# Layer 0 of a graph network: VectorE adds the count products from PSUM without ScalarE's copies

## The edit

The bf16 staging tile and ScalarE's two copies for each count product go. VectorE reads each product from its two PSUM banks, with one addition for each bank, straight into the ring; the next product waits for those additions. The counts of a quad now stand at three places of a slot, one each, on TensorE and on VectorE, and the one-hot tiles for a count three ahead are made right behind each addition.

```diff
@@ -49,7 +49,6 @@
 WIDE = 128
 TYPES = 3
 MSGS = 3
-STAGES = 4
 COUNT_HOTS = 3
 SEG_RING = 1024
 ACT_HOTS = 3
@@ -169,7 +168,7 @@
                   "msg": MSGS * GC * (D + 2), "hot": MSGS * GC * WIDE,
                   "type_off": ACT_HOTS * made_w // 2, "vec": 2 * D, "work": WORK0 * D}
         seg_w = {"seg_ring": SEG_RING + WIDE, "types_i": TYPES * made_w, "vT": 2 * D,
-                 "staged": STAGES * KEYS // 2, "lo_hot": COUNT_HOTS * P // 2, "key_hot": COUNT_HOTS * KEYS // 2}
+                 "lo_hot": COUNT_HOTS * P // 2, "key_hot": COUNT_HOTS * KEYS // 2}
         WORK1 = 5
         late_w = {"h_res": NB * D, "rows": RING * GC * D,
                   "count_tile": ATILES * HTILE * PASS_COLS // 2}
@@ -1301,8 +1300,8 @@
 
             def counts_at(position):
 
-                quad = [i for i in range(ND if first else 0) if i * NG // ND == position // 2]
-                return quad[-1:] if position % 2 else quad[:-1]
+                quad = [i for i in range(ND if first else 0) if i * NG // ND == position // 3]
+                return quad[position % 3:position % 3 + 1]
 
             halves = ((0, HT0), (HT0, TPW))
 
@@ -1403,11 +1402,10 @@
                         reached = (dst_below(GW * w) // P) - SEG_RING // P
                         assert reached < 0 or start[order.index(min(reached, NB - 1))] + 1 < last_quad(w) + TURN
 
-                    staged = lent_seg("staged").bitcast(BF16).rearrange("p (r t w) -> p r t w", r=STAGES, t=TPW)
                     seg_ring = lent_seg("seg_ring", 2)
                     ring_at = base_cur[0:1, :].bitcast(I32)
-                    s_count_hot, s_count, s_staged, s_counted, s_zeroed, s_type_last = (
-                        lsem(n) for n in ("s_count_hot", "s_count", "s_staged", "s_counted", "s_zeroed", "s_type_last"))
+                    s_count_hot, s_count, s_counted, s_zeroed, s_type_last = (
+                        lsem(n) for n in ("s_count_hot", "s_count", "s_counted", "s_zeroed", "s_type_last"))
                     s_count_out = [lsem(f"s_count_out{i}") for i in range(LAPS)]
                     s_folded = lsem("s_folded")
                     s_rdeg, s_ddst, s_vT, s_vT_cp, s_o = (
@@ -1556,7 +1554,7 @@
                             if first and s + TYPES + 1 < NG:
                                 load_types(s + TYPES + 1)
                             if first:
-                                for i in counts_at(2 * s - 4) + counts_at(2 * s - 3):
+                                for i in [i for third in range(3) for i in counts_at(3 * (s - 1) + third)]:
                                     for k in stores_behind(i):
                                         store_counts(k)
                             else:
@@ -1647,16 +1645,6 @@
                                 act.copy(window_sum[:, w % 2, 0:sum_cols],
                                          seg_bank[w % 2][:, 0:sum_cols]).then_inc(s_evac, 1)
 
-                        def stage_count(i):
-
-                            act.wait_ge(s_count, i + 1)
-                            if i >= STAGES:
-                                act.wait_ge(s_counted, i - STAGES + 1)
-                            for h, (lo, hi) in enumerate(halves):
-                                last = act.copy(staged[:, i % STAGES, lo:hi, :].rearrange("p t w -> p (t w)"),
-                                                bank[2 + h][:, 0:(hi - lo) * KEY_W])
-                            last.then_inc(s_staged, 1)
-
                         def sqrt_var(b):
                             act.wait_ge(s_var, b + 1)
                             act.activation(rstd[:, 1, b:b + 1], rstd[:, 0, b:b + 1], ACT.Sqrt).then_inc(s_std, 1)
@@ -1668,12 +1656,8 @@
                         for s in range(slots):
                             if first:
                                 evacuate(s)
-                                for i in counts_at(2 * s - 1):
-                                    stage_count(i)
                                 if s + 2 < NG:
                                     type_offs(s + 2)
-                                for i in counts_at(2 * s):
-                                    stage_count(i)
                                 for b in at(s, 2):
                                     act.wait_ge(s_vT, b + 1)
                                     if b >= 2:
@@ -1796,6 +1780,11 @@
                             dve.tensor_scalar(key_hot[:, slot, :], iota_key[:, :], src_dst_key[:, i:i + 1], None,
                                               ALU.is_equal).then_inc(s_count_hot, 1)
 
+                        def next_hots(i):
+
+                            if i + COUNT_HOTS < ND:
+                                count_hots(i + COUNT_HOTS)
+
                         def count_add(i):
 
                             for k in range(LAPS, STORES):
@@ -1808,11 +1797,14 @@
                             if cleared:
                                 dve.wait_ge(s_zeroed, cleared)
                             at_col = dve.value_load(chunk_at[0:1, i:i + 1], min_val=0, max_val=(COUNT_RING - 1) * HTILE)
-                            dve.wait_ge(s_staged, i + 1)
+                            dve.wait_ge(s_count, i + 1)
                             if i:
                                 dve.wait_ge(s_counted, i)
-                            cols = count_ring[:, :, bass.ds(at_col, KEY_W)]
-                            dve.tensor_tensor(cols, cols, staged[:, i % STAGES, :, :], ALU.add).then_inc(s_counted, 1)
+                            for h, (lo, hi) in enumerate(halves):
+                                cols = count_ring[:, lo:hi, bass.ds(at_col, KEY_W)]
+                                product = bank[2 + h][:, 0:(hi - lo) * KEY_W].rearrange("p (t w) -> p t w", w=KEY_W)
+                                last = dve.tensor_tensor(cols, cols, product, ALU.add)
+                            last.then_inc(s_counted, 1)
                             for k in stores_behind(i):
                                 if k >= LAPS and k % LAPS == 0:
                                     fold = count_ring[:, :, 0:KEY_W]
@@ -1911,7 +1903,7 @@
                                               ALU.subtract, ALU.mult).then_inc(s_ready, 1)
 
                         if first:
-                            for i in counts_at(0) + counts_at(1):
+                            for i in range(COUNT_HOTS):
                                 count_hots(i)
                             for g in range(min(2, NG)):
                                 type_last(g)
@@ -1930,25 +1922,27 @@
                                     degrees(b)
                                 if s < NG:
                                     message(s, 1)
-                                for i in counts_at(2 * s - 2):
+                                for i in counts_at(3 * s):
                                     count_add(i)
                                 for b in at(s, 3):
                                     give(b)
-                                for i in counts_at(2 * s + 2):
-                                    count_hots(i)
+                                for i in counts_at(3 * s):
+                                    next_hots(i)
                                 if s < NG:
                                     message(s, 2)
+                                for i in counts_at(3 * s + 1):
+                                    count_add(i)
+                                    next_hots(i)
                                 if s < NG:
                                     message(s, 3)
                                     window_hots(s)
                                 for b in at(s, 1):
                                     take(b)
+                                for i in counts_at(3 * s + 2):
+                                    count_add(i)
+                                    next_hots(i)
                                 if s + 2 < NG:
                                     type_last(s + 2)
-                                for i in counts_at(2 * s - 1):
-                                    count_add(i)
-                                for i in counts_at(2 * s + 3):
-                                    count_hots(i)
                                 for w in turned_at(s):
                                     add_window(w)
                                 for b in at(s, 3):
@@ -2036,7 +2030,7 @@
 
                             pe.wait_ge(s_count_hot, i + 1)
                             if i:
-                                pe.wait_ge(s_staged, i)
+                                pe.wait_ge(s_counted, i)
                             for h, (lo, hi) in enumerate(halves):
                                 last = pe.matmul(bank[2 + h][:, 0:(hi - lo) * KEY_W], lo_hot[:, i % COUNT_HOTS, :],
                                                  key_hot[:, i % COUNT_HOTS, lo * KEY_W:hi * KEY_W], start=True, stop=True)
@@ -2127,10 +2121,12 @@
                             if first:
                                 if s < NG:
```

(6 more changed lines are left out.)

## The program it belongs to

```python
edge_index = jnp.stack([src, dst])
x = _layernorm(x + L0(x, edge_index, edge_type_500, ...))   # layer 0
x = _layernorm(x + L1(x, edge_index, ...))                  # three mean-aggregating layers

# layer 0, cut down
m = clifford_linear(h_src * r_uv, msg_w, msg_b)             # h_src = h[src], r_uv = relation_emb[edge_type]
m = m * sigmoid(r_uv @ gate_w.T + gate_b) * norm            # norm from the degrees of src and dst
h_out = clifford_linear(h + segment_sum(m, dst), upd_w, upd_b)

# the other layers, three times
mean_nb = segment_sum(x[src], dst) / max(deg, 1)
out = mean_nb @ Wl.T + bl + x @ Wr.T
```

## Where the time went without the edit

| what | value |
|---|---|
| time, median of 3 | 3710.68 us (3704.81 to 3717.78) |
| the profiled execution's own time | 3711.72 us |
| its span, first to last instruction | 3709.6 us |
| granted TensorE clock, mean | 0.921 of full speed |
| busy over the span: TensorE matmul, VectorE, ScalarE, GpSimd | 3067.6, 2510.7, 2338.8, 2157.1 us |

### Profiler output for the unedited kernel

The page is one execution under the profiler, slowest core; times in us unless marked ns, Lnnn a source line. Parts: engine busy times, 40 slices in busy tenths (PEclk is TensorE's granted clock), DMA queues, the critical chain, the costliest instruction groups (busy, mean ns, idle before and its releaser), DMA issues. The chain is left out here.

```text
span 3709.6 us, 55957 instructions
## 1 busy us (share of the span) xinstructions
PE 3067.6 (83%) x17027; PEld 2599.4 (70%) x17027; DVE 2510.7 (68%) x5700; ACT 2338.8 (63%) x4157; POOL 2157.1 (58%) x1993
## 2 busy tenths in 40 slices
PE   5467778878878788778859999969999977999985
PEld 4456666767766676667648888857888876777774
DVE  7857777877777777777746566555556654666676
ACT  1056666666666666666638778747777756777761
POOL 5266666766656666666536556556555555555551
PEclk6579999999999999999979999989999988999998
DMA  4245554545544555555456556547556537555552
GB/s 126 79 126 136 137 149 133 151 129 141 143 130 130 146 144 140 145 141 142 120 187 207 175 182 190 158 155 225 178 180 183 179 108 246 187 185 181 182 157 78
DMA packets 345442, 575.72 MB, mean 155 GB/s; under 512 B 44709, under 2 KB 242678, under 8 KB 345142
## 3 DMA queue, kind: packets, MB, share of 16 engines
q1 hardware_dynamic: 249753, 316.82, 27.7%
q0 software_dynamic: 91872, 252.80, 24.6%
q10 hardware_dynamic: 3517, 2.48, 0.2%
HBM read 487.13 MB, written 84.78 MB: 154 GB/s over the span
## 5 line engine op out<-in xcount | busy, mean ns | idle before, releaser
L1485 POOL DMA_INDIRECT rows_arena<-table_h,src_idx x936 | 997.9, 1066 | 801.1 <-DVE row_pairs L1827 455.6
L1485 POOL DMA_INDIRECT rows_arena<-table_scaled_x,src_idx x782 | 886.6, 1134 | 553.1 <-DVEq L1761 308.8
L2055 PE MATMUL bank<-wide_counts,h_pairs 128*128 128x512 f32 (+1 forms) x4704 | 1083.3, 385 | 103.4 <-ACT wide_counts L1635 68.6
L2055 PEld LDWEIGHTS bank<-wide_counts,h_pairs 128*128 128x128 f32 x4704 | 850.7, 193 | 279.1 <-issue 87.2
L1992 PE MATMUL bank<-rel_pairs,ftype_hot 125*128 125x258 f32 x4688 | 755.8, 311 | 51.1 <-ACT ftype_hot L1613 51.1
L1835 DVE TENSOR_TENSOR h_pairs<-rows_arena,h_pairs 128x512 fp32r<-128x512 f32 x600 | 400.2, 682 | 479.9 <-ACT h_pairs L1632 328.1
L1992 PEld LDWEIGHTS bank<-rel_pairs,ftype_hot 125*128 125x128 f32 x4688 | 664.2, 203 | 84.5 <-ACT ftype_hot L1613 51.3
L1635 ACT CAST wide_counts<-rows_arena 128x1024 fp32r<-128x1024 bf16 (+1 forms) x600 | 634.7, 1058 | 16.7 <-DMA rows_arena<-edge_counts 15.8
L1632 ACT CAST h_pairs<-rows_arena 128x512 fp32r<-128x512 f32 x600 | 367.6, 613 | 363.2 <-PE bank L2055 211.4
L1656 ACT CAST rows_arena<-bank 128x448 bf16<-128x448 f32 (+1 forms) x940 | 426.7, 505 | 260.5 <-remote 83.3
L2041 PE MATMUL bank<-rows_arena 128*128 128x448 bf16 (+1 forms) x940 | 257.7, 357 | 314.2 <-ACT rows_arena L1656 232.6
(11 more groups left out here) (186 smaller groups left out, 3269.5 us busy)
## 6 DMA issues: line engine op xcount, KB each, us to landing
rows_arena<-edge_counts SPq DMA_DIRECT2D x273, 512.0 KB
edge_counts<-fcount SPq DMA_DIRECT2D x60, 832.0 KB
rows_arena<-in_edge_type_dram SPq DMA_DIRECT2D x195, 187.5 KB
rows_arena<-table_h SPq DMA_DIRECT2D x36, 512.0 KB, 5.1
rows_arena<-table_h,src_idx POOLq DMA_INDIRECT x936
rows_arena<-table_scaled_x,src_idx POOLq DMA_INDIRECT x782
table_h<-chunk_info SPq DMA_DIRECT2D x96, 128.0 KB
rows_arena<-edge_counts SPq DMA_DIRECT2D x39, 256.0 KB
```

The source lines that it names most:

```text
L1485: pool.indirect_dma_start(out=rows[:, g % ring, c, :], out_offset=None, in_=table[:, :], in_offset=bass.IndirectOffsetOnAxis(ap=src_idx[:, ...
L2055: last = pe.matmul(bank[2 + h][:, 0:cols_of(w)], h_pairs[:, v % HALVES, part, b % HALF, h * P:(h + 1) * P], wide_counts[:, v % HALVES, b % ...
```

## A guess before measuring

No engine was taken as full, but VectorE as limiting: 128 us of added work less 85 us of filled waits leaves 43 us per 255 additions, about 80 us over layer 0's 470, giving 3790 us, range 3700 to 3850 us.

## On the chip

Slower: a run takes 5.1% more time than it did.

The kernel took 3906.22 us (median of 10 runs, 3887.12 to 3922.47) against 3710.97 us for the kernel before: a ratio of 1.0514, 95% interval 1.0483 to 1.0545. The medians differ by 195 us. The profiled execution has a span of 3897.2 us.

A forecast was written before the change was run, and what follows sets the result against it.

The forecast's parts named there:

- The price of the new additions: Layer 0, VectorE: two fp32 additions estimated at 620 and 550 ns, 0.5 us more for each of 255 additions, 128 us.
- VectorE as the limit: Layer 0: VectorE's 128 us of extra work exceeds its 106 us of removable waits; 85 us filled, about 80 us slower overall.
- VectorE's own waits: Layer 0, 900 us stretch: 106 us ahead of messages, staged copies and the ring's clearing, of which 85 us would be filled.
- The wait that was named but not priced: Layer 0: TensorE waits for VectorE's additions before the next product, so a fifth of VectorE's 106 us of waits stays unfilled.
- The rival, a gain from the copies' removal: Layer 0: TensorE's copy waits pace the loop, additions cost less; a quarter of 122.6 us returns, about 3655 us; faster 0.16.

## Review

### Why the prediction was wrong: it priced VectorE's load, and the cost was the hand-over of the banks

The main cause: in layer 0 TensorE's time is its work plus its wait ahead of the count products, and the change made the release of its one pair of count banks depend on VectorE's in-order program. With each product put into one bank (half of each count is then overwritten) and the two banks taken in turn, so that a product waits for the addition two before it, and all work kept, the kernel took 3778.44 us instead of 3906.22 us: 128 of the 195 us came back, and they are the price of this hand-over.

- **The direction (slower, 0.76)** was right, but mostly by luck: the load on VectorE that was given as its reason cost little in the runs. The size was not right: 3790 us was forecast, with 3700 to 3850 us as the range, and 3906.22 us was measured.
- **The price of the new additions** was right. The forecast had 620 and 550 ns, and 1.0 us of VectorE's time for the pair. The trace has 618 and 546 ns, and 0.99 us from the start of a pair to the next instruction. The Trainium skill, page "VectorE: DVE Perf Modes", section "The perf-mode tier table (the rule you actually need)", has two-tensor operations at twice the rate for bf16 in SBUF and at the single rate with any operand in PSUM. The trace agrees: 589 ns for 832 columns from SBUF, 0.71 ns a column, against 618 ns for 448 columns from PSUM, 1.38 ns a column.
- **The step that failed: VectorE as the limit.** The forecast set 128 us of extra work for each 255 additions against 106 us of VectorE's own waits, let four fifths of them be filled, and kept the rest as the cost, about 80 us in all. Little was filled: the waits of the same kinds were still 62.4 us for 226 additions in the kernel after (45.4 us ahead of messages, 17.0 us for the ring's clearing), 0.28 instead of 0.42 us for each addition. For load alone the 80 us are about twice what was measured: the kernel before with 0.48 us of unread work behind each addition, 226 us in all, took 3752.55 us, 41 us more. But load was not what the change mainly cost. The kernel after with about as much work taken off VectorE, by leaving out the one-hot tiles of all products but the first three (2.73 us busy for each addition instead of 3.22 us), took 3884.12 us, only 22 us less.
- **The wait that was named but not priced.** The forecast said that TensorE would now wait for VectorE's additions, and used that only to leave a fifth of VectorE's waits unfilled. It called the 122.6 us that TensorE had waited for copies removed. They were not removed: TensorE's idle time ahead of a count product rose from 0.66 to 0.98 us. The profile before had the clue. In the 900 us of layer 0 from 600 us on, TensorE's 725.54 us of work and its 168.0 us of idle time ahead of this one group fill 893.5 us, so the time of layer 0 is TensorE's work plus this wait. The question to ask was what the change does to this wait. Before, ScalarE freed the banks while VectorE added the copy 12.5 us after the start of its product, on the mean, with two to four more products started in between. After, each product waits for the addition before it, and that stands behind messages, norms and the clearing of the ring in VectorE's program. The banks are not held much longer on the mean (2.98 instead of 2.89 us), but TensorE is ready for the second product of a quad (four chunks of edges) after 1.49 us of work from the start of the first, and the banks come free only 3.39 us after that start. Of TensorE's 221.0 us of idle time, 192.0 us stand there. In one long case the banks came free after 5.29 us, with TensorE idle for 3.93 us.
- **TensorE's own work grew too.** For each count product its busy time rose from 2.86 to 3.02 us, a third of the extra time in the stretch, with a granted clock of 0.90 instead of 0.94 and the 128x258 sums at 437 instead of 395 ns. The waits and the lower clock came together; the clock was not changed by itself in any run, so what it cost is not shown apart from the waits.
- **The rival, a gain from the copies' removal,** did not come about. Its first condition, that TensorE's waits at the count products set the time of layer 0, is what the profiles show, but those waits grew instead of shrinking. ScalarE's busy time fell from 580.16 to 326.42 us in the stretch, and no gain shows from it.
- **What the hand-over does not explain:** 67 of the 195 us remain with the two banks taken in turn. VectorE's load does not show in them: taking 0.5 us for each product off it there moved the ratio to the kernel before only from 1.0184 to 1.0168, inside both intervals. The three places alone, with ScalarE's copies put back, cost 56 us (3767.05 us), so the order of the additions is a likely rest, which no run shows by itself; which of its waits it is was not separated, and neither was the clock's share.

### What to carry to other kernels

Before removing a copy out of PSUM, ask who frees the bank and when: here ScalarE's copy let TensorE run two to four products ahead of VectorE, while the addition straight from PSUM made each product wait until VectorE came to the one before, in its own order. Look for the one group of instructions whose idle time ahead, with its engine's busy time, fills the stretch: a change is priced by what it does to that wait first, and only then by the busy time that it adds to another engine. The Trainium skill, page "Perfetto Trace Analysis", section "Matmuls", advises to let independent matmul groups rotate through different PSUM banks so that their evacuation overlaps the next group's matmuls. Taking the two banks in turn here agrees, with 128 us less for the same work.

### What the runs showed of the hardware

After a wait the granted clock of TensorE can fall to the lower of its two levels, 1.2 instead of 2.4 GHz, and the wait is then paid twice. In the kernel after, TensorE was idle for 3.93 us ahead of a count product at 1008 us:

```profile
1003.90:1008.00 4.10, 0.26 (x3) 0.05 (x1) 3.19 (x9) 0.00 (x0) 3.19 (x3) 0.98 0.67 174
1008.00:1010.60 2.60, 2.51 (x11) 2.22 (x12) 2.31 (x7) 0.00 (x0) 1.01 (x1) 0.50 0.40 105
```

The third number from the right is the granted clock. In the 2.60 us behind the wait it was 0.50 of full speed. The count product then took 0.85 us, which took 0.53 us at full clock, and the eight relation matmuls behind it 2.17 us instead of 1.26 us. Not every wait had this effect: behind 1.66 us of idle time the count product at 1023.67 us took 0.51 us, with 1.00 of full speed granted from 1023.67 to 1024.20 us.
